# One kernel, one change: the attention values by 64 partitions and 64 columns, all tokens of a step in one place of the stream

## The diff under test

The values are computed by 16 matmuls a step on 64 rows, each with 64 columns (4 tokens by 16 heads), in place of 8 on 128 rows with 128 columns. The upper 64 rows of the array write tokens 0 to 31 into bank `po[0]`, the lower 64 rows write tokens 32 to 63 into `po[1]`, in turn. For this the tokens are dealt differently to the rows: in `logits`, and in the load of `v4`, which becomes two DMAs of 64 rows. All 16 matmuls stand in one place, where the first half's stood; the second half's values no longer stand two or three blocks later. `PARTS` gets an entry of its own for `att_square`, and the second halves of square, mean square, rstd and apply come one block earlier than before.

```diff
-PARTS = {0: {"shift": 0, "exp": 0, "weights": 1, "values": (4, 6), "meansq": (5, 7), "apply": (5, 7)},
-         1: {"shift": 0, "exp": 3, "weights": 4, "values": (6, 9), "meansq": (7, 10), "apply": (7, 11)}}
+PARTS = {0: {"shift": 0, "exp": 0, "weights": 1, "values": 4, "square": (4, 5), "meansq": (5, 6), "apply": (5, 6)},
+         1: {"shift": 0, "exp": 3, "weights": 4, "values": 6, "square": (6, 8), "meansq": (7, 9), "apply": (7, 10)}}
...
-                        e.dma_start(v4[u % 2][:, :].rearrange("p (g d) -> p g d", g=8),
-                                    vd.rearrange("(u g t) (h d) -> u (t h) g d", u=16, g=8, t=8, h=H)[u]
-                                    ).then_inc(v4_in[u % 2], 16)
+                        for k in range(2):
+                            e.dma_start(v4[u % 2][64 * k:64 * k + 64, :].rearrange("p (g d) -> p g d", g=8),
+                                        vd.rearrange("(u g t) (h d) -> u (t h) g d", u=32, g=8, t=4, h=H)[2 * u + k]
+                                        ).then_inc(v4_in[u % 2], 16)
...
-                            t = 8 * g + 2 * tp
+                            t = 32 * (tp // 2) + 4 * g + 2 * (tp % 2)
...
-            def values(u, k):
-                if k == 0:
-                    e.wait_ge(v4_in[u % 2], 16 * (u // 2 + 1))
-                    e.wait_ge(a_bd, 2 + 4 * (u + 1))
+            def values(u):
+
+                e.wait_ge(v4_in[u % 2], 32 * (u // 2 + 1))
+                e.wait_ge(a_bd, 2 + 4 * (u + 1))
                 if u >= 1:
-                    e.wait_ge(a_ap, 2 * u + k - 1)
-                for g in range(4 * k, 4 * k + 4):
-                    ins = e.matmul(po[k][:, 128 * (g % 4):128 * (g % 4 + 1)], v4[u % 2][:, 128 * g:128 * (g + 1)],
-                                   bd[u % 2][:, 128 * g:128 * (g + 1)], start=True, stop=True)
-                ins.then_inc(a_pv, 1)
+                    e.wait_ge(a_ap, 2 * u)
+                for g in range(8):
+                    for k in range(2):
+                        rows = slice(64 * k, 64 * k + 64)
+                        at = 128 * g + 64 * k
+                        ins = e.matmul(po[k][:, 64 * g:64 * g + 64], v4[u % 2][rows, 128 * g:128 * (g + 1)],
+                                       bd[u % 2][rows, at:at + 64], start=True, stop=True)
+                        if g == 7:
+                            ins.then_inc(a_pv, 1)
...
-                for u, k in parts_at(n, "values"):
+                for u, k in parts_at(n, "square"):
                     att_square(u, k)
```

More of the change, by code:

```diff
@@ L468, in _ @@
                     mean_square(u, k)
-                for u, k in parts_at(n, "values"):
-                    values(u, k)
+                for u, _ in parts_at(n, "values"):
+                    values(u)
                 if n in BASE:
```

## What the kernel has to compute

```python
q = _split_qk(x @ Wq.T, b, n) * SCALE          # (b, n, 2*H, D), H=16, D=64
k = _split_qk(x @ Wk.T, b, n)
v = (x @ Wv.T).reshape(b, n, H, 2 * D).transpose(0, 2, 1, 3)
att = softmax(einsum('bnqd,bnkd->bnqk', q, k))  # 32 x 32 for each token
diff = att[:, :, :H, :H] - lam * att[:, :, H:, H:]
out = einsum('bnah,bhnd->bnad', diff, v)        # 16 x 16 by 16 x 128 for each token
out = out * rsqrt(mean(out * out, axis=-1) + EPS) * (1.0 - LAM_INIT)
return out.reshape(b, n, DIM) @ Wo.T + bo
```

## Baseline

| | us |
|---|---|
| median of 3 runs | 1830.41 (1828.69 to 1833.85) |
| the profiled execution | 1827.61 |
| its span on the slowest core (core 1) | 1826.1 |
| the spans of the 8 cores | 1823.1 to 1826.1 |
| TensorE busy | 1804.3 (99%) |
| VectorE, ScalarE, GpSimd busy | 708.7, 348.0, 149.5 |

### Profiler output for the unedited kernel

The page is one execution under the profiler, slowest core; times in us unless marked ns, Lnnn a source line. Parts: engine busy times, 40 slices in busy tenths (PEclk is TensorE's granted clock), DMA queues, the critical chain, the costliest instruction groups (busy, mean ns, idle before and its releaser), DMA issues.

```text
span 1826.1 us, 25185 instructions; the slowest of 8 cores (1823.1 to 1826.1 us)
## 1 busy us (share of the span) xinstructions
PE 1804.3 (99%) x9448; PEld 825.1 (45%) x9448; DVE 708.7 (39%) x1084; ACT 348.0 (19%) x440; POOL 149.5 (8%) x161
## 2 busy tenths in 40 slices
PE   6999999999999999999999999999999999999999
PEld 3444444444444444444444444444444444444444
DVE  4030366363554552544334136344243143223411
ACT  3116566221332212320200001000000000000000
POOL 1260443002000000000000000100000000000000
PEclk9999999999999999999999999999999999999999
DMA  9696765537444444445544454544444444444444
GB/s 288 206 244 214 222 187 171 182 124 241 160 166 159 161 163 159 167 145 185 202 152 158 151 185 164 194 152 156 153 150 150 152 157 152 150 150 153 155 153 150
DMA packets 100261, 314.37 MB, mean 172 GB/s; under 512 B 18864, under 2 KB 27312, under 8 KB 98224
## 3 DMA queue, kind: packets, MB, share of 16 engines
q1 hardware_dynamic: 83472, 279.20, 45.3%
q0 software_dynamic: 8352, 31.47, 5.4%
q10 hardware_dynamic: 8320, 2.10, 0.8%
HBM read 289.65 MB, written 12.58 MB: 166 GB/s over the span
## 4 chain that ended last, share of the span: by engine, by line
PE 96%; DMA 1%; DVE 1%; issue 0%; ACT 0%; SPq 0%; POOL 0%; DVEq 0%; ACTq 0%; POOLq 0%
PE pd L444 89%; PE pd L434 5%; DMA ws<-wv 1%; PE pd L368 1%; PE lg L394 1%; DMA kd<-kA 0%; PE po L405 0%; PE pm L413 0%; PE po L368 0%; ACT L515 0%; ACT kA L546 0%; DVE mabs L705 0%; DVE mhl L707 0%; DVE mhl L706 0%; DVE mabs L716 0%
## 5 line engine op out<-in xcount | busy, mean ns | idle before, releaser
L444 PE MATMUL pd<-act,ws 128*128 128x512 bf16 x5632 | 1226.1, 379 | 0.2
L444 PEld LDWEIGHTS pd<-act,ws 128*128 128x128 bf16 x5632 | 549.3, 98 | 658.3 <-issue 0.2
L444 PE MATMUL pd<-hid,ws 128*128 128x512 bf16 x2048 | 445.9, 379 | 1.0 <-DVE x1A L771 0.7
L444 PEld LDWEIGHTS pd<-hid,ws 128*128 128x128 bf16 x2048 | 199.6, 98 | 242.8 <-issue 3.8
L761 DVE TENSOR_TENSOR hid<-gs,pd 128x512 bf16<-128x512 f32 x128 | 87.7, 686 | 481.0 <-PE pd L444 481.0
L560 ACT ACTIVATE gs<-pd 128x512 f32<-128x512 f32 x128 | 76.4, 597 | 766.4 <-PE pd L444 759.9
L771 DVE TENSOR_TENSOR x1B<-x1B,pd 128x512 f32<-128x512 f32 x64 | 43.4, 686 | 152.3 <-PE pd L444 152.3
L434 PE MATMUL pd<-ws,act 128*128 128x512 bf16 x448 | 98.3, 379 | 0.0
L771 DVE TENSOR_TENSOR x1A<-x1A,pd 128x512 f32<-128x512 f32 x64 | 43.3, 685 | 108.8 <-PE pd L444 108.7
L434 PEld LDWEIGHTS pd<-ws,act 128*128 128x128 bf16 x448 | 43.7, 98 | 52.2
L684 DVE TENSOR_TENSOR act<-po,rso 128x512 bf16<-128x512 f32 x32 | 32.4, 1012 | 82.6 <-ACT rso L519 82.4
(11 more groups left out here) (103 smaller groups left out, 787.9 us busy)
## 6 DMA issues: line engine op xcount, KB each, us to landing
ws<-wg SPq DMA_DIRECT2D x128, 512.0 KB, 3.2
ws<-wu SPq DMA_DIRECT2D x128, 512.0 KB, 3.3
ws<-wd SPq DMA_DIRECT2D x128, 512.0 KB, 3.2
ws<-wv SPq DMA_DIRECT2D x32, 512.0 KB, 5.5
ws<-wq SPq DMA_DIRECT2D x32, 512.0 KB, 5.6
ws<-wk SPq DMA_DIRECT2D x32, 512.0 KB, 4.0
ws<-wo SPq DMA_DIRECT2D x32, 512.0 KB, 3.9
vd<-vtk POOLq DMA_DIRECT2D x32, 128.0 KB, 4.3
```

What stands on the lines that cost most here:

```text
L444: ins = e.matmul(bank[:, :], w_slot(w)[:, 128 * c:128 * (c + 1)], rhs, start=(c == 0), stop=(c == NCH - 1))
```

## Measured

The kernel now needs 0.82% more time.

The changed kernel is slower: the ratio of its time to that of the kernel before is 1.0082, with a 95% interval of 1.0056 to 1.0107. (Its runs have a median of 1852.37 us against 1832.58, but some of both kernels' were disturbed and the ratio leaves those out.) 1.0082 of the 1830.41 us shown ahead is 1845.4 us; 1844.5 was forecast. The profiled execution took 1845.18 us, with spans from 1836.6 to 1843.6 us over the cores, median 1838.5, against 1823.1 to 1826.1, median 1824.3, before: 14.2 us more.

The account below looks back on a forecast made before the run. TensorE's stream was taken as the bound, busy 1804.3 of 1826.1 us. 11.5 (waits) + 2.3 (values) + 0.44 (keep_two) = +14.3 on 1827.61 gives 1841.9; with 2.8 for the median 1844.7, stated as 1844.5; range 1837 to 1851.

Parts of the forecast that it names:

- the second square behind exp and the k eviction in ScalarE's queue: Steps 0 to 6: TensorE waits 1.5 us at the second mean square for ScalarE's square; +1.64 us a step, 11.5 in all.
- E: End of the block at which values of step u and logits of step u+1 stand; second square forecast ready 9.98 us later.
- The period: Spacing of first-half attention steps 0 to 6: 9.98 + 0.22 + 6.91 = 17.11 us against 15.47 before.
- about 10: TensorE's total wait on ScalarE's second square in the changed profile: 7 waits of some 1.3 to 1.8 us each.
- The values' arithmetic: Values part on TensorE: 0.70 us a step (0.22 to 1.15) against 0.44, a loss of 0.26; nine steps, 2.3 us.
- The doubt whether the halves of the array overlap with weights of 128 columns: Values matmuls: logits' rows show overlap only for 32-column weights; halves running in turn would give 1848.8 us, inside the range.
- The wait behind keep_two: Second half, two ends of keep_two runs: TensorE's 0.36 us wait for VectorE grows by 0.22 each, +0.44 us in all.
- The rival of "no wait": Second mean square: TensorE arrives no earlier than ScalarE's result, only arithmetic remains; 1826.9 to 1834.6 us; 7%.
- The shorter wait: First half: VectorE's tiny L651 parts from GpSimd's copy, chain up to 0.7 us earlier, +0.94 a step, 1839.7 us; 10%.
- The split load: GpSimd's v load in two issues, up to 1.9 us for 0.94; costs nothing as long as its space stands.
- The clock: Rival: TensorE's granted clock falls for half a block at each of seven waits, 12 us more, 1856 us; 6%.

Follow-up runs that it names:

- e2: Kernel before with its 128-row matmuls and single load, only values joined and squares, mean squares, applies at the new places; first logits to end 1639.3 us against 1626.1, ratio 1.0068.
- e4: Changed kernel with k of the second half evicted into contiguous rows, so a shorter eviction (does not compute the layer); first logits to end 1627.3 us against 1626.1 before.
- e5: Changed kernel with GpSimd's copy of the second half's q made contiguous, so shorter (does not compute the layer); first logits to end 1635.0 us against 1626.1 before.
- e3: Changed kernel with all places as before, 64-row values matmuls on one half of the array at each place; first logits to end 1631.9 us against 1626.1, ratio 1.0049.
- e6: Changed kernel with each step's 16 values matmuls issued twice in a row; first logits to end 1641.4 us against 1626.1 before.
- e1: Changed kernel with second square, mean square and apply of steps 0 to 7 back at their old places; first logits to end 1634.8 us against 1626.1, ratio 1.0077.
- e7: Kernel before with only the v load split into two DMAs of 64 partitions; first logits to end 1626.1 us, as before, ratio 1.0002.
- e8: Changed kernel, first half's second squares at old places, second half's values directly ahead of the next step's logits; first logits to end 1633.2 us against 1626.1, ratio 1.0064.

## Review

### Why the prediction was right, and where it missed

**Direction, size, mechanism.** 14.3 us were forecast; the spans grew by 14.2 and the stretch by 13.2. The step that carried it, the second square behind exp and the k eviction in ScalarE's queue, stands in the trace, seven times, 10.07 to 10.14 us behind E for the forecast's 9.98. e2 shows that the order alone costs it, e4 and e5 that the wait shortens as its two links do.

**The period: 17.29 us for 17.11.** The term that was too small is ScalarE's square and the way from it to TensorE: 0.60 + 0.14 = 0.74 us were counted, with the 0.14 taken from a result of VectorE, and 0.84 passed (228.21 to 229.05). The rest is 0.05 to 0.06 us by which the square starts later in all steps but the first. e2 shows the same step by step, on core 1, without a change of form ahead of its values:

```profile
231.28 0.61 PE L405 MATMUL po<-bd,v 128*128 128x128 bf16 x8
...
240.57 0.59 ACT L511 ACTIVATE sqo<-po 128x512 bf16<-128x512 f32 x1
...
241.41 0.38 PE L413 MATMUL pm<-sqo,ones_s 128*128 128x512 bf16 x1 [1.63 <-ACT sqo L511]
...
248.54 0.61 PE L405 MATMUL po<-bd,v 128*128 128x128 bf16 x8
```

The mean square starts 10.13 us behind the values for 9.98, and from there to the next values it is 7.13 us, as counted (0.22 + 6.91). The price of the changed kernel's form, 0.09 us a step, does not lengthen the period: it falls ahead of the wait. Seven steps cost 12.6 us (121.00 from step 0 to step 7, for 108.36), for 11.5. Since the values took less than was forecast, the wait is longer: 12.0 us in all, for "about 10".

**The values' arithmetic: the mis-sized term.** "I take 0.43 + 0.10 + 0.17 = 0.70 us, a loss of 0.26 us" came out at 0.23 + 0.09 + 0.11 = 0.43 us, a gain of 0.01. The doubt whether the halves of the array overlap with weights of 128 columns was not borne out (e3, e6): 29 ns a pair. Nine steps gave -0.1 us, not +2.3. The Trainium skill (TensorEngine Tiling (Array Packing), Key Properties) says that a change of the tiling mode drains TensorE; in these traces a change costs 0.09 us in and 0.11 us out. The speedup of up to 2 that the Trainium skill gives for a contraction of 64 or less (same page, Theoretical Speedup) holds for the work alone, 0.23 us against 0.44, and the two changes take it back.

**The wait behind keep_two**: 1.2 us for 0.7, +0.5 for the forecast +0.44. With 12.6 and -0.1 this makes 13.0 of the 13.2 us. The further 1.0 us in the spans is not from the change: it stands ahead of the first logits. So a part of the agreement of 14.3 with 14.2 is luck: two errors that cancel in part, -1.1 on the period and +2.4 on the arithmetic, and the start.

**What was not seen.** The text named the second square as the one price of the order. The joined values also move the need for the second apply, by two blocks; in the changed kernel that is hidden behind the longer wait, and e1 brought it out at 1.35 us a step. The rival of "no wait" was therefore farther off than stated: with the square's wait taken away by its old place alone the loss is 8.7 us, not the draw. A shorter k eviction takes both waits away (e4, +1.2).

**The rivals.** The shorter wait needed copy and L651 to part; they did not (222.30 and 222.35). The split load cost nothing, as said (e7). The clock did not fall at the seven waits: TensorE's granted clock was 1.00 between 200 and 350 us of the changed kernel on core 3. It did fall in e1, in whose step the wait stands directly ahead of the values and logits. Two blocks of its core 0 behind them, 15 matmuls of each recorded:

```profile
291.63 3.40 PE L449 MATMUL pd<-act,ws 128*128 128x512 bf16 x15
...
297.82 5.08 PE L449 MATMUL pd<-act,ws 128*128 128x512 bf16 x15 [0.21 <-issue]
```

and the granted clock over the second of them, 0.65 as a mean (fields: length, PE busy, PEld, DVE, ACT, POOL, PEclk, DMA, GB/s):

```profile
297.80:302.70 4.90, 4.88 (x15) 1.90 (x15) 3.47 (x4) 1.02 (x1) 0.41 (x1) 0.65 0.43 121
```

It happened once on each of three cores, and their stretch is 1636.4 to 1636.6 us for 1634.5 to 1634.8 on the others: 1.9 us for a fall. So such a fall exists, behind three of the 48 waits of e1's eight cores. What decides it is not shown: e8 has the same 48 waits, and its eight stretches lie within 0.6 us, so none fell there. The changed kernel's eight lie within 0.3 us, so none of its waits did it.

### What to carry to other kernels

Joining two small parts of a stream to save changes of form also joins their needs: list, for the joined place, every buffer that both must find empty and every result that both must find ready, and see which of them was a block or two from late. Where an in-order engine evicts long strided blocks between the links of a chain, moving a link and its reader forward by a block does not bring the link's result forward by as much. Here the second square stood behind exp and the k eviction before and after; it starts 0.5 us earlier (9.72 us behind E before, 9.23 now), while TensorE asks for it a block earlier, and the slack is gone. For small edits, measure from an event that all cores reach the same way to the end, not over the span: here it repeated to about 0.2 us where spans shook by several.

### What the runs showed that was not expected

**A transpose of 11.5 us in ScalarE's queue.** The 4.1 us wait of the slowest core is from the layer norm's DMA transposes, ahead of the attention. In the changed kernel, ScalarE on core 3:

```profile
130.69 11.50 ACTq L498 DMA_TRANSPOSE act<-xn  x1
142.35 0.60 ACT L551 ACTIVATE qst<-pd 128x512 bf16<-128x512 f32 x1 [12.07 <-issue]
```

and the same transpose on core 1 of the kernel before:

```profile
130.51 4.45 ACTq L493 DMA_TRANSPOSE act<-xn  x1
```

Its issue holds ScalarE, the q blocks aren't evicted, and TensorE waits 4.07 us. Afterwards the granted clock stood at its lower level, 1.2 GHz (fields as above):

```profile
143.90:147.30 3.40, 3.40 (x10) 1.21 (x9) 0.00 (x0) 3.40 (x2) 1.52 (x1) 0.51 1.23 80
```

It is not from the change: e7, which is the kernel before but for its load, had a wait of 5.0 us there on one core (span 1833.6 for 1823.5 to 1827.6 on the others), e5 one of 7.8. As the slowest core sets the time, this early place shakes the time by more than most edits to the attention move it. What makes a transpose slow was not tried.

**GpSimd's copy and VectorE.** A 128x32 operation on VectorE takes 0.18 us by itself (e5) and 0.75 to 0.90 under GpSimd's strided copy in the kernel before on core 1, in seven of the eight steps of the first half, ending with it to 0.05 us. In the first step it starts 0.16 us ahead of the copy's end and takes 0.20. VectorE's other operations of the chain kept their length beside the same copy (L649 and L654, 1.2 us in all kernels).

**The two halves of the array** share nothing that shows at 64 columns: 8 matmuls on one half and 16 on both took the same 0.34 us.
